# Columns of h in the order (batch, part), and fp32 matmuls in four column groups, in a conditioned residual LSTM

**Profile.** The page is one execution under the profiler, slowest core; times in us unless marked ns, Lnnn a source line. Parts: engine busy times, 40 slices in busy tenths (PEclk is TensorE's granted clock), DMA queues, the critical chain, the costliest instruction groups (busy, mean ns, idle before and its releaser), DMA issues. The chain is left out here.

```text
span 2676.6 us, 125786 instructions
## 1 busy us (share of the span) xinstructions
PE 2443.3 (91%) x57089; PEld 2112.3 (79%) x57089; DVE 1990.6 (74%) x8168; ACT 532.3 (20%) x2115; POOL 33.3 (1%) x12
## 2 busy tenths in 40 slices
PE   5689999999999999999999999999999999999996
PEld 2368888888888888888888888888888888888875
DVE  2147777777777777777777777777777777777776
ACT  2211122122112212211221121122112112211211
POOL 2200000000000000000000000000000000000000
PEclk8899999999999999999999999999999999999999
DMA  9910000000000000000000000000000000000000
GB/s 305 317 71 6 8 11 11 11 11 11 8 7 11 11 11 11 11 7 7 11 11 11 11 11 7 7 11 11 11 11 11 8 6 11 11 11 11 7 7 6
DMA packets 55665, 70.16 MB, mean 26 GB/s; under 512 B 11397, under 2 KB 44369, under 8 KB 54105
## 3 DMA queue, kind: packets, MB, share of 16 engines
q1 hardware_dynamic: 50056, 51.44, 6.3%
q10 hardware_dynamic: 5072, 10.67, 1.7%
HBM read 53.69 MB, written 8.39 MB: 23 GB/s over the span
## 5 line engine op out<-in xcount | busy, mean ns | idle before, releaser
L525 PE MATMUL ps_rec<-wh_parts,h_sb 128*32 128x256 bf16 x49152 | 1445.2, 274 | 161.0 <-DVE h_sb L745 153.3
L525 PEld LDWEIGHTS ps_rec<-wh_parts,h_sb 128*32 128x32 bf16 x49152 | 1222.3, 97 | 337.3 <-DVE h_sb L745 258.4
L714 DVE STREAM_TRANSPOSE xw<-ps_rec 128x256 f32<-128x256 f32 x1024 | 453.6, 443 | 284.7 <-PE ps_rec L525 284.7
L720 DVE TENSOR_REDUCE w_sb<-xw 128x64 f32<-128x256 f32 x1024 | 611.3, 597 | 17.6
L375 ACT ACTIVATE gates<-w_sb 128x64 f32<-128x64 f32 x1024 | 262.6, 256 | 1553.5 <-DVE w_sb L720 1553.5
L505 PE MATMUL ps_prep<-pool_region,wx_sb 128*128 128x128 f32 x4096 | 531.9, 282 | 0.9 <-DVE pool_region L699 0.9
L505 PEld LDWEIGHTS ps_prep<-pool_region,wx_sb 128*128 128x128 f32 x4096 | 478.4, 191 | 60.3 <-issue 60.0
L378 ACT ACTIVATE w_sb<-gates 128x16 f32<-128x16 f32 x1024 | 220.8, 216 | 477.8 <-DVE gates L731 477.8
L736 DVE SCALAR_TENSOR_TENSOR h_sb<-gates,w_sb 128x16 f32<-128x16 f32 x1024 | 173.5, 169 | 144.1 <-ACT w_sb L378 144.1
L726 DVE SCALAR_TENSOR_TENSOR w_sb<-gates 128x32 f32<-128x32 f32 x1024 | 196.2, 192 | 16.3
L741 DVE TENSOR_TENSOR h_sb<-h_sb 128x16 f32<-128x16 f32 x1024 | 179.0, 175 | 35.1
(11 more groups left out here) (96 smaller groups left out, 588.7 us busy)
## 6 DMA issues: line engine op xcount, KB each, us to landing
w_sb<-in_L_cond_W_dram SPq DMA_DIRECT2D x16, 2048.0 KB, 26.7
x_sb<-in_x_dram SPq DMA_DIRECT2D x512, 16.0 KB
out_dram<-w_sb SPq DMA_DIRECT2D x512, 16.0 KB
xw<-in_L_cond_Wh_dram ACTq DMA_DIRECT2D x16, 256.0 KB, 12.4
xw<-in_L_cond_Wx_dram ACTq DMA_DIRECT2D x16, 256.0 KB, 10.3
pool_region<-in_L_cond_W_dram SPq DMA_DIRECT2D x1, 1024.0 KB, 5.7
wx_sb<-in_L_cond_base_up_dram ACTq DMA_DIRECT2D x1, 1024.0 KB, 14.7
down_sb<-in_L_cond_base_down_dram ACTq DMA_DIRECT2D x4, 256.0 KB, 23.8
```

Source lines behind the costliest of these rows:

```text
L525: last = nc_mm(ps_rec[nh][GROUP * j:GROUP * j + GROUP, 0:GATES * HU], h_bits[:, c, :, 1], rhs[:, :, u0:u0 + HU], start=(first and w == 0), ...
L714: nc.vector.transpose(dst, ps_rec[nh][:, 0:GATES * HU]).then_inc(turn_done[nh], 1)
L720: nc.vector.tensor_reduce(inputs[nh], src, AX.X, ALU.add).then_inc(inputs_done[nh], 1)
```

**Old kernel.**

| what | value |
|---|---|
| time, median of 3 runs | 2677.02 us (2675.12 to 2678.97) |
| profiled execution: time, span | 2678.44 us, 2676.6 us |
| granted TensorE clock, mean | 0.99 |
| PE (TensorE matmul) busy | 2443.3 us, 91%, 57089 records |
| PEld (TensorE weight load) busy | 2112.3 us, 79%, 57089 records |
| DVE (VectorE) busy | 1990.6 us, 74%, 8168 instructions |
| ACT (ScalarE) busy | 532.3 us, 20%, 2115 instructions |
| POOL (GpSimd) busy | 33.3 us, 1%, 12 instructions |

**Task.**

```python
c = layernorm(ada_emb) * ln_gamma + ln_beta
w = gelu(c @ W1 + bias1) @ W2 + bias2            # (8, 4 * 512 * 8)
a1, b1, a2, b2 = [t.reshape(B, D, 8) for t in split(w, 4)]
u = einsum('btd,bdr->btr', x, a2)
mid = gelu(x @ base_down + einsum('btr,blr->btl', u, b2))
v = einsum('blr,btl->btr', b1, mid)
x = x + x + mid @ base_up.T + einsum('bkr,btr->btk', a1, v)

def step(h, c, xw_t):                            # xw = x @ Wx + b
    i, f, o, g = split(xw_t + h @ Wh, 4)
    c = sigmoid(f) * c + sigmoid(i) * tanh(g)
    return sigmoid(o) * tanh(c), c               # 512 steps, one after the other
x = x + hs                                       # h of all steps
```

**Modification.** Two things are changed. The 32 columns of h in a chunk are ordered (batch, part) and no longer (part, batch), so a value of h and its two remainders are adjacent, and the values of one part are 16 bytes apart. `xw` is laid out as (gate and chunk, batch, time) and no longer as (time, gate, chunk, batch): the transpose writes runs of four elements (16 bytes) where it wrote runs of eight, the reduction reads its four addends from adjacent words where they were 256 bytes apart, and the addition of the bias at line 707 writes elements that are 80 bytes apart where it wrote runs of eight. Second, each fp32 matmul that prepares a block, 128x128 weights times 128 columns, becomes four matmuls of 128x32 weights in the four column groups, by the new helper `by_columns`; `keep_warm` stays as it is.

```diff
--- before.py
+++ after.py
@@ -135,10 +135,11 @@
 
 
 
+
         LEAD = GROUP // B
         SLOT_W = GATES * HG
-        xw = [sb(f"xw{i}", [P, 2, BT + LEAD, SLOT_W]) for i in range(2)]
-        stages = [xw[i][:].rearrange("p h t g -> p (h t g)")[:, 0:GATES * D] for i in range(2)]
+        xw = [sb(f"xw{i}", [P, 2, GATES * HC, B, BT + LEAD]) for i in range(2)]
+        stages = [xw[i][:].rearrange("p h k b t -> p (h k b t)")[:, 0:GATES * D] for i in range(2)]
         up_raw = wx_sb[:, 0].rearrange("p (k l) -> p k l", k=KC)
 
 
@@ -211,11 +212,13 @@
 
         def halves(tile, part):
 
-            lo = (part + 1) * B
-            return [tile[:, HC * nh:HC * nh + HC, lo:lo + B] for nh in pair]
-
-        h2, rest1, rest2 = (halves(h_sb, part) for part in range(PARTS))
+            of_part = tile.rearrange("p k (b q) -> p q k b", b=B)[:, part + 1]
+            return [of_part[:, HC * nh:HC * nh + HC] for nh in pair]
+
+        h2, rest1, rest2 = (halves(h_sb[:], part) for part in range(PARTS))
         h2_hi, rest1_hi = (halves(h_bits[:, :, :, 1], part) for part in range(PARTS - 1))
+
+        h_all = h_sb[:].rearrange("p k (b q) -> p q k b", b=B)[:, 1]
 
         def rank_columns(q, c):
 
@@ -464,6 +467,13 @@
                     last = turn(bank[0:BR, c * P:c * P + P], ada[:, q, c, :], ident[:])
                 last.then_inc(rows_turned, 1)
 
+            def by_columns(dst, weights, rhs, start, stop):
+
+                for g in range(NG):
+                    cols = slice(GROUP * g, GROUP * g + GROUP)
+                    last = nc_mm(dst[cols], weights[:, cols], rhs, start=start, stop=stop, tile_position=(0, GROUP * g))
+                return last
+
             def low_rank_matmul(i, bank, weights, rhs, rank_weights, rank_rhs, rank_taken, together=False):
 
 
@@ -473,10 +483,10 @@
                 l, c = divmod(i, KC + 1)
                 dst, cols = bank[:, l * TOK:l * TOK + TOK], slice(l * P, l * P + P)
                 if c < KC:
-                    return nc_mm(dst, weights[:, c, cols], rhs[:, c], start=(c == 0 and not (together and l)), stop=False)
+                    return by_columns(dst, weights[:, c, cols], rhs[:, c], start=(c == 0 and not (together and l)), stop=False)
                 if l == 0:
                     pe.wait_ge(prep_taken, rank_taken)
-                return nc_mm(dst, rank_weights[:, cols], rank_rhs, start=False,
+                return by_columns(dst, rank_weights[:, cols], rank_rhs, start=False,
                              stop=(l == KC - 1 or not together))
 
             def prep(m16, k, par, banks=rank_x1_banks):
@@ -486,13 +496,13 @@
                     if unit == "u":
                         if i == 0:
                             pe.wait_ge(x_turned, m16 + 16)
-                        last = nc_mm(ps_rank[:, 0:TOK], rank_columns(2, i), x_t[:, i], start=(i == 0), stop=(i == KC - 1))
+                        last = by_columns(ps_rank[:, 0:TOK], rank_columns(2, i), x_t[:, i], start=(i == 0), stop=(i == KC - 1))
                     elif unit == "mid":
                         last = low_rank_matmul(i, ps_mid, down_sb, x_t, b2_t, u_m, m16 + TAKEN["u"])
                     elif unit == "v":
                         if i == 0:
                             pe.wait_ge(prep_taken, m16 + TAKEN["mid"])
-                        last = nc_mm(ps_rank[:, 0:TOK], rank_columns(1, i), mid_t[:, i], start=(i == 0), stop=(i == KC - 1))
+                        last = by_columns(ps_rank[:, 0:TOK], rank_columns(1, i), mid_t[:, i], start=(i == 0), stop=(i == KC - 1))
                     elif unit == "x1":
                         last = low_rank_matmul(i, ps_x1, up_t, mid_t, a1_t, v_m, m16 + TAKEN["v"])
                     else:
@@ -502,7 +512,7 @@
                             pe.wait_ge(prep_taken, m16 + TAKEN[f"wx{piece - 2}" if piece > 1 else "x1"])
                         h, c = divmod(i, KC)
                         col = g * D + (HC * nh + h) * P
-                        last = nc_mm(ps_prep[piece % 2][:, h * TOK:h * TOK + TOK], wx_sb[:, c, col:col + P],
+                        last = by_columns(ps_prep[piece % 2][:, h * TOK:h * TOK + TOK], wx_sb[:, c, col:col + P],
                                      x1_t[par][:, c], start=(c == 0), stop=(c == KC - 1))
                 last.then_inc(prep_mm, 1)
 
@@ -701,7 +711,7 @@
                     else:
                         piece = int(unit[2:])
                         nh, g = divmod(piece, GATES)
-                        dst = xw[par][:, nh, LEAD:, g * HG:g * HG + HG].rearrange("p t (c b) -> p c t b", b=B)
+                        dst = xw[par][:, nh, g * HC:g * HC + HC, :, LEAD:].rearrange("p c b t -> p c t b")
                         src = ps_prep[piece % 2][:, 0:HC * TOK].rearrange("p (c t b) -> p c t b", c=HC, b=B)
                         bias = gate_bias[:, nh, g].unsqueeze(2).unsqueeze(3).broadcast_to([P, HC, BT, B])
                         last = tt(dst, src, bias, ALU.add)
@@ -710,14 +720,13 @@
 
             def turn_half(t, s, par, nh):
                 dve.wait_ge(rec_mm[nh], t + 1)
-                dst = xw[par][:, nh, s:s + LEAD].rearrange("p q (k b) -> p k q b", b=B)
-                nc.vector.transpose(dst, ps_rec[nh][:, 0:GATES * HU]).then_inc(turn_done[nh], 1)
+                nc.vector.transpose(xw[par][:, nh, :, :, s:s + LEAD], ps_rec[nh][:, 0:GATES * HU]).then_inc(turn_done[nh], 1)
 
             def gate_inputs(t, s, par, nh):
 
                 dve.wait_ge(turn_done[nh], t + 1)
-                src = xw[par][:, nh, s + 1:s + 1 + LEAD].rearrange("p q g -> p g q")
-                nc.vector.tensor_reduce(inputs[nh], src, AX.X, ALU.add).then_inc(inputs_done[nh], 1)
+                nc.vector.tensor_reduce(inputs[nh].rearrange("p (k b) -> p k b", b=B),
+                                        xw[par][:, nh, :, :, s + 1:s + 1 + LEAD], AX.X, ALU.add).then_inc(inputs_done[nh], 1)
 
             def products(t, nh):
 
@@ -761,7 +770,7 @@
                 hidden(t, 1)
                 remainder1(t, 1)
                 remainder2(t, 1)
-                stt(y_t[par][:, :, s * B:s * B + B], h_sb[:, :, B:2 * B], 0.5, x1_t[par][:, :, s * B:s * B + B],
+                stt(y_t[par][:, :, s * B:s * B + B], h_all, 0.5, x1_t[par][:, :, s * B:s * B + B],
                     ALU.mult, ALU.add).then_inc(y_added, 1)
                 if s == Y_STEP and output:
                     turn_y(t - s - BT, 1 - par)
```

**Effect.** The edit saved 4.1% of the run time.

| | before | after |
|---|---|---|
| time, median | 2677.97 us (2675.12 to 2678.97) | 2567.14 us (2565.76 to 2569.83) |
| ratio to before | | 0.9589, 95% interval 0.9572 to 0.9606 |
| span of the profiled execution | 2676.6 us | 2564.4 us |
| granted clock, mean | 0.99 | 0.99 |
| PE records | 57089 | 78569 |

A forecast was written before the change was run, and what follows sets the result against it. VectorE's loop was taken as the limit, TensorE close behind: 0.25 us saved a step, some 0.08 in four slots with eight matmuls, so 3.3 us a block, 102 us over 31 blocks, 4 in the last: 2572 us, range 2530 to 2685.

The forecast's parts named there:

- The loop through VectorE sets the step, TensorE is close behind: LSTM step: VectorE's loop limits; period 4.88 us whether TensorE waits 0.28 us (seven fp32 matmuls) or not (eight).
- A reduction becomes 0.165 us shorter, as its read no longer hops: VectorE's reduction of 256 elements: 597 ns falls to about 430 with its four addends adjacent, twice in a step.
- Two of them give 0.33 us a step; ScalarE's tanh of the cell costs 0.05 of the second, and h's 16 byte steps 0.03: 0.25 us: Step's loop: two reductions save 0.165 us each, less 0.05 for tanh and some 0.03 for writing h; about 0.25 left.
- Writing the bias with hops is hidden: VectorE's bias addition: may take 0.6 to 0.8 us, but lies where VectorE waits for TensorE.
- The transpose is not in the sum, its runs only get shorter: VectorE's transpose ahead of the reduction: named in the loop, but given no cost or saving in the prediction.
- fp32 matmuls in four column groups cost as much as whole ones: TensorE's block preparation: two records become eight, 235 ns if groups overlap as the recurrence's do, so as long as now.
- The rival, half rate and 3300 us: TensorE's grouped fp32 matmuls at half rate: 0.45 us each, step about 6.2 us, kernel 3300 us; chance of slower 0.23.
- The four slots with eight matmuls gain only 0.08 us each: Slots with eight fp32 matmuls on TensorE: gain only some 0.08 us, where those with six or seven gain 0.25.
- the first step of a block: Start of each block: no term of its own; slots with six or seven fp32 matmuls were to gain 0.25 us.
- The last block: Final block, counted apart from the 31 others: 4 us gained.

**Why the prediction was right, and in which steps it was not.**

The forecast was 2572 us with a range of 2530 to 2685; measured were 2567.14 us. **The main cause: the reduction over the four addends reads adjacent words, 416 ns instead of 597, twice in each of 512 steps, on the loop that sets the step.** With the new layout alone, and the fp32 matmuls left whole, the kernel takes 2574.37 us, 0.9614 of the time before (0.9600 to 0.9628), so the layout brings some 104 of the 111 us. Giving the hops back to one reduction, with all else as changed, costs 59.3 us in the first half and 95.7 us in the second. That the total came within 5 us of the forecast is partly luck, as several terms were off in opposite directions.

- **The loop through VectorE sets the step, TensorE is close behind.** Right. Steps with six, seven and eight fp32 matmuls all went from about 4.87 to 4.64 us, but for the first of each block.
- **A reduction becomes 0.165 us shorter, as its read no longer hops.** Right in kind and nearly in size: 0.181 us, 0.71 ns an element. With hops of 32 instead of 256 bytes it stayed at 612 ns, as slow as with 256 bytes beside the same grouped matmuls (611), so between these two the length of the hop does not count, and adjacency does. The Trainium skill's Vector Engine (DVE) Microarchitecture Reference (5.2, "The SBUF access granule: adjacent pairs") has a stream at full rate as long as it comes in runs of two or more words that start on an 8 byte boundary, and about 0.65 cycle more per element, 1.73 ns against 1.054, for a read that hops at every element, more for small steps than for large ones: the 0.71 ns here agree, but steps of 32 and 256 bytes cost the same. The runs of four start on an odd word in every other step here, and all reductions took 409 to 427 ns.
- **Two of them give 0.33 us a step; ScalarE's tanh of the cell costs 0.05 of the second, and h's 16 byte steps 0.03: 0.25 us.** The sum was near, at 0.23 to 0.24 measured, but three of its terms were mis-sized, and they cancelled by luck. The *first* reduction brought only 0.116 us of its 0.181, because the transpose behind it then waits for TensorE's second half; a copy of 64 elements put there cost nothing (2566.85 us). The *second* brought all of it, 0.187 us: the new h of half 0 comes 0.16 us sooner, so the tanh of the cell takes at most 0.02 us away, and 0.03 us come back between that h and TensorE's start, as the gates of half 1 are ready sooner too. If the two may be added (no run had hops in both), they are 0.30 us, so what the new layout costs is an estimated 0.05 to 0.07 us a step and not 0.03: 0.30 less the 0.24 that a step gained, or less the 0.25 that lie between the changed kernel and the one with the groups alone (2694.21 us). Which instructions cost it was not tested; each of the three h updates in a row on the path takes 14 to 23 ns longer.
- **Writing the bias with hops is hidden.** Right: 417 to 606 ns, in the estimated 0.6 to 0.8 us, and VectorE still waits 0.31 us for TensorE behind it.
- **The transpose is not in the sum, its runs only get shorter.** Right: 443 to 456 ns. It needed h's new order: with h in the old order the transpose has to hop, takes 640 ns, and the kernel 2636.83 us.
- **fp32 matmuls in four column groups cost as much as whole ones.** Right for each one more, 0.22 us in both (1.92 less 1.70 us for eight and seven in groups, 2.05 less 1.83 whole), and not for the whole stretch: eight take 1.92 us in groups and 2.05 whole, and begin 0.07 us sooner behind the recurrence's first matmul. The rival, half rate and 3300 us (its own terms, 2.75 us for the recurrence and seven times 0.45, give a step of about 6 us and not 6.2), rested on grouped fp32 matmuls that took 113 to 122 ns a record of 256 columns at both levels of the clock. With their moving columns read from adjacent words they took 60 ns at a granted clock of 1.00 (2.4 GHz) and 113 ns at 0.53, near its lower level of 1.2 GHz. So the reads had held them at full clock, not the groups. The Trainium skill's SBUF — State Buffer (the note on cachelines) says that accesses want two or more hits in a line of 16 bytes for full bandwidth; reads 32 bytes apart make one, and these runs agree: at full clock they had about half the rate.
- **The four slots with eight matmuls gain only 0.08 us each.** Wrong: 0.24, as the others. The prediction took TensorE's 2.75 us for the recurrence and 2.05 for eight matmuls as a floor of 4.80 us, and two things in that failed. The modelled end of a busy stretch runs past the time at which the next matmul can start: with the new layout and whole matmuls these slots took 4.77, 4.77, 4.72 and 4.71 us, so TensorE did hold them up, but by less. And the groups do not leave TensorE's part as it was: the eight matmuls begin 2.68 us after the recurrence's first and take 1.92, so TensorE is no longer the limit in any slot. Four slots at 0.16 us over 31 blocks are 20 us too little in the forecast. Against it stands that the first step of a block was taken to gain 0.25 us and gained 0.10 (5.03 to 4.93 us), 5 us less, and that the other steps gained 0.23 and not 0.25, 8 us less.
- **What the groups bring.** Some 7 us on the new layout (2574.37 to 2567.14): with whole matmuls three slots a block take 0.07 to 0.13 us more, of which the next slot has 0.05 back. On the old layout they cost 16 us (2694.21 us, ratio 1.006, 1.0045 to 1.0075). The prediction had no such cost.

In the profiled executions the 31 blocks that prepare another took 2418.9 us from first step to first step and take 2311.0, 107.9 less, where the forecast had 102. The last block gave 3.3 us (4 forecast), and the first step began 0.9 us sooner.

**What to carry to other kernels.**

Lay a tile out so that the words a reduction adds are adjacent, let the producer write them in runs too, and push the hopping access to an operation that waits anyway. When several operations on one engine get shorter, price each by what it releases (the next operation of the same engine, another engine's result, the tanh behind it), not by its duration; two experiments that give the old cost back to one of them at a time tell the shares. "No idle time before" in a pipelined engine's rows is not proof that it is the limit: see whether the period is any longer than where it does wait. With the layout alone, slots with seven matmuls took 4.65 us without a wait of TensorE in the rows, and slots with six took 4.64 with a wait of 0.25.

**What the runs showed of the hardware that was not expected.**

- Beside grouped fp32 matmuls on TensorE a VectorE reduction that reads with hops of 256 bytes took 612 ns, where it took 598 beside whole ones; with hops of 32 bytes it took 611, and 601 in the last block, where the matmuls are whole. With hops of 80 bytes, in one half of the new layout, there was no such difference (607 ns beside them and 605 in the last block in the first half, 598 and 596 in the second), and none with adjacent words (416 ns with and without). So it is not hopping as such, and what it is was not tested; that it is TensorE's reading of the moving columns once for each group is a guess.
- `STREAM_TRANSPOSE` of 256 elements pays for hopping writes about as the addition of the bias does: 444 ns with runs of 32, 443 with runs of eight, 456 with runs of four, 640 with none, 0.77 ns an element against 0.74.
- fp32 matmuls of 256 columns with hopping reads took nearly the same time at half the granted clock as at full clock (122 ns a record at 0.52 and 121 at 1.00, in stretches of 32); with adjacent reads 113 at 0.53 and 60 at 1.00.
